# Masks ahead of the table's parts, level-2 rows copied by ScalarE, one spread and a weight product ahead of the first picks

## The edit

VectorE makes both masks before it waits for the table. The copy of the level-2 rows moves from VectorE to ScalarE, between `read_spread(3)` and `read_spread(4)`. TensorE does `fuse_w0()` and `spread(3)` before it waits for the table's parts, and `pick(1)` in one piece between `spread(4)` and `spread(5)`. The loads of `w1T` and `w2T` get a semaphore of their own, `embed_in`, so that `fuse_w0()` waits for `tokw` alone. VectorE's comparisons, choices and sums are put in another order; the reciprocal `recs` moves behind `read_k0(0)`. GpSimd sets `vs` to zero at its start. SyncE issues the load of `w1f` before it waits for `recs`.

```diff
@@ sync: loads
-                                   (w2T, "w2T", tokw_in), (w1T, "w1T", tokw_in)):
+                                   (w2T, "w2T", embed_in), (w1T, "w1T", embed_in)):
...
+            sp.dma_start(w1f[:], a["w1f"]).then_inc(ffnw_in, 16)
+
             sp.wait_ge(recs_in, 1)
             sp.dma_start(recrow[:, 0:HID]...)
             sp.dma_start(recrow[:, HID:HID + D]...)
-            sp.dma_start(w1f[:], a["w1f"]).then_inc(ffnw_in, 16)
@@ gpsimd
             nc.gpsimd.memset(table_probe[:], 0.0).then_inc(pool_set, 1)
+            nc.gpsimd.memset(vs[:], 0.0).then_inc(pool_set, 1)
...
-            pool.wait_ge(onehot_in, HALVES * NCH)
-            nc.gpsimd.memset(vs[:], 0.0).then_inc(pool_set, 1)
@@ scalar
             read_spread(3)
+            act.wait_ge(pick_in, 1)
+            nc.scalar.copy(rows2[:], PS[:, pick_bank(0), 0:2 * ROWLEN]).then_inc(rows2_in, 1)
             read_spread(4)
             read_spread(5)
-            act.wait_ge(tokw_in, 48)
+            act.wait_ge(tokw_in, 16)
@@ vector
+            make_mask(1, mask1, mask1_in)
+            make_mask(0, mask0, mask0_in)
+
             dve.wait_ge(tab_in, 16)
...
             nc.vector.tensor_tensor(out=tabparts[:, 2], ...).then_inc(tabparts_in, 1)
-            find_spread(1, both halves)
-            make_mask(1, mask1, mask1_in)
-            find_spread(2, both halves)
-            dve.wait_ge(pick_in, 1)
-            nc.vector.tensor_copy(rows2[:], picked(0)).then_inc(rows2_in, 1)
-            make_mask(0, mask0, mask0_in)
-            choose1()
-            find_spread(3, both halves)
-            choose0(2)
-            find_spread(4, both halves)
-            sum1()
-            choose0(3)
-            find_spread(5, both halves)
-            sum0(2)
-            dve.wait_ge(alphas_in, 16)
-            nc.vector.reciprocal(recs[:], recs[:]).then_inc(recs_in, 1)
-            choose0(4); sum0(3)
-            dve.wait_ge(text_in, 16)
-            statistics(0); sum0(4); variance(0); choose0(5); add_epsilon(0); sum0(5)
+            find_spread(1), find_spread(2), find_spread(3), both halves each
+            choose1()
+            find_spread(4, both halves)
+            choose0(2)
+            sum1()
+            find_spread(5, both halves)
+            sum0(2); choose0(3); sum0(3)
+            dve.wait_ge(text_in, 16)
+            statistics(0); choose0(4); variance(0); sum0(4); add_epsilon(0); choose0(5); sum0(5)
             normalise(0)
...
             read_k0(0)
             nc.vector.tensor_copy(identb[:], ident).then_inc(ident_in, 1)
+            dve.wait_ge(alphas_in, 16)
+            nc.vector.reciprocal(recs[:], recs[:]).then_inc(recs_in, 1)
@@ tensor
             def fuse_w0():
-                pe.wait_ge(tokw_in, 48)
+                pe.wait_ge(tokw_in, 16)
             def embed2():
                 ps = next_small("y2T")
                 wait_small("t2T")
+                pe.wait_ge(embed_in, 32)
...
             spread(2)
+            fuse_w0()
+            spread(3)
             pe.wait_ge(tabparts_in, 1)
             pick(0, 2)
-            spread(3)
-            pick(1, 1, range(0, 3))
             spread(4)
-            pick(1, 1, range(3, 6))
+            pick(1, 1)
             spread(5)
-            pick(1, 1, range(6, CHUNK))
-            fuse_w0()
             pick(2, 0)
```

More of the change, by code:

```diff
@@ L216, in build @@
         idxrow_in, blk_in, tab_in, const_in, idxcol_in = sem("idxrow_in"), sem("blk_in"), sem("tab_in"), sem("const_in"), sem("idxcol_in")
-        tokw_in, text_in, alphas_in, scale_in, interp_in, wqkv_in, y2rest_in = sem("tokw_in"), sem("text_in"), sem("alphas_in"), sem("scale_in"), sem("interp_in"), sem("wqkv_in"), sem("y2rest_in")
+        tokw_in, embed_in, text_in, alphas_in, scale_in, interp_in, wqkv_in, y2rest_in = sem("tokw_in"), sem("embed_in"), sem("text_in"), sem("alphas_in"), sem("scale_in"), sem("interp_in"), sem("wqkv_in"), sem("y2rest_in")
         wo_in, ffnw_in, ffnw2_in, recs_in, recrow_in = sem("wo_in"), sem("ffnw_in"), sem("ffnw2_in"), sem("recs_in"), sem("recrow_in")
@@ L580, in _ @@
             nc.vector.tensor_tensor(out=tabparts[:, 2], in0=tabrest[:], in1=tabparts[:, 1], op=ALU.subtract).then_inc(tabparts_in, 1)
+            for c in (1, 2, 3):
+                for half in range(HALVES):
+                    find_spread(c, half)
+            choose1()
             for half in range(HALVES):
-                find_spread(1, half)
-            make_mask(1, mask1, mask1_in)
+                find_spread(4, half)
+            choose0(2)
+            sum1()
             for half in range(HALVES):
-                find_spread(2, half)
-            dve.wait_ge(pick_in, 1)
-            nc.vector.tensor_copy(rows2[:], picked(0)).then_inc(rows2_in, 1)
-            make_mask(0, mask0, mask0_in)
-            choose1()
-            find_spread(3, 0)
-            find_spread(3, 1)
-            choose0(2)
-            find_spread(4, 0)
-            find_spread(4, 1)
-            sum1()
-            choose0(3)
-            find_spread(5, 0)
-            find_spread(5, 1)
-            sum0(2)
-            dve.wait_ge(alphas_in, 16)
-            nc.vector.reciprocal(recs[:], recs[:]).then_inc(recs_in, 1)
-            choose0(4)
+                find_spread(5, half)
+            sum0(2)
+            choose0(3)
             sum0(3)
@@ L605, in _ @@
             statistics(0)
+            choose0(4)
+            variance(0)
             sum0(4)
-            variance(0)
+            add_epsilon(0)
             choose0(5)
-            add_epsilon(0)
             sum0(5)
```

## The computation

```python
# tokenizer, for patch sizes p = 1, 2, 4 with index lists idx0, idx1, idx2
t = patches(x, p)[:, idx_p]                       # gather along a Hilbert curve
y_p = t.reshape(B, tokens_p, 16 * p * p * 3) @ W_p.T + b_p      # 256, 64, 16 tokens
h = concat([y_1, interp_linear(y_2, 256), interp_linear(y_4, 256)]) @ Wf.T + bf
h = concat([h, txt], axis=1)                      # 384 x 192
# attention, 12 heads of 16, softmax over the QUERY axis
h = h + attention(layernorm(h), Wq, bq, Wk, bk, Wv, bv, Wo, bo)
# feed-forward, 768 hidden, activations and weights rounded to integers in -8..7
xq = round(clip(layernorm(h) / alpha_a1.mean(), -8, 7)); wq1 = round(clip(w1 / alpha_w1, -8, 7))
x1 = clip(gelu(xq @ wq1.T * alpha_w1 * alpha_a1.mean() + b1), -10, 10)
hq = round(clip(x1 / alpha_a2.mean(), -8, 7)); wq2 = round(clip(w2 / alpha_w2, -8, 7))
h = h + hq @ wq2.T * alpha_w2 * alpha_a2.mean() + b2
```

## Baseline

| what | value |
| --- | --- |
| device time, median of 3 runs | 71.74 us (69.6 to 73.43) |
| the profiled execution | 69.6 us |
| its span on the slowest core, core 6 | 67.4 us (all cores 66.9 to 67.4) |
| granted clock of TensorE, by core | 0.965 to 1.000 |
| busy: TensorE, VectorE, ScalarE, GpSimd | 84%, 74%, 59%, 31% |

### Profiler output for the unedited kernel

How to read it: one execution, slowest core, us unless ns; L and a number is a source line. 1 busy time by engine, 2 the same in 40 slices (tenths; PEclk the granted TensorE clock), 3 DMA queues, 4 the chain that set the end, 5 groups by cost and what they waited for, 6 DMA issues and landing times.

```text
span 67.4 us, 1711 instructions; the slowest of 8 cores (66.9 to 67.4 us)
## 1 busy us (share of the span) xinstructions
PE 56.9 (84%) x652; PEld 33.5 (50%) x652; DVE 49.7 (74%) x148; ACT 39.7 (59%) x110; POOL 20.8 (31%) x42
## 2 busy tenths in 40 slices
PE   5993999989998999999999998399999958867600
PEld 2362998989557774653333312122489714523300
DVE  3339957999948416848999599979997897199640
ACT  3429693111333544989989883999999333695000
POOL 2000000024116000429998056658111075600120
PEclk9999999999999999999999999999999999999655
DMA  0778973000496056500000000000000000000013
GB/s 0 71 200 222 171 191 120 0 10 2 95 290 145 5 75 212 209 33 0 5 0 0 10 0 0 0 0 0 0 0 0 10 0 0 0 0 0 0 58 117
DMA packets 2775, 3.79 MB, mean 56 GB/s; under 512 B 836, under 2 KB 2190, under 8 KB 2768
## 3 DMA queue, kind: packets, MB, share of 16 engines
q1 hardware_dynamic: 2624, 3.66, 22.4%
q10 hardware_dynamic: 144, 0.03, 0.3%
HBM read 3.39 MB, written 0.30 MB: 55 GB/s over the span
## 4 chain that ended last, share of the span: by engine, by line
PE 52%; DVE 23%; ACT 11%; DMA 5%; issue 3%; SPq 1%; DVEq 0%
PE PS L950 12%; PE PS L757 10%; ACT probs L421 8%; PE PS L876 5%; DMA tabrow<-in_tab 5%; PE PS L779 4%; PE PS L958 4%; PE PS L859 3%; DVE hhi L710 3%; DVE negmax L635 3%; PE PS L865 3%; PE PS L742 2%; DVE w1q L575 2%; ACT probs L448 2%; DVE hq L714 2%
## 5 line engine op out<-in xcount | busy, mean ns | idle before, releaser
L421 ACT ACTIVATE probs<-PS,negmax 128x384 f32<-128x384 f32 x36 | 20.4, 583 | 3.0 <-DVE negmax L635 3.0
L635 DVE TENSOR_REDUCE negmax<-PS 128x1 f32<-128x384 f32 x36 | 18.2, 546 | 4.0 <-PE PS L950 3.6
L950 PE MATMUL PS<-qh,kh 32*128 32x384 f32 (+1 forms) x72 | 11.1, 533 | 1.7 <-ACT probs L421 1.6
L779 PE MATMUL PS<-const-float32-0.0 128*128 128x512 bf16 x22 | 7.5, 472 | 1.5 <-PEq L1137 0.8
L757 PE MATMUL PS<-tabparts,probs 128*128 128x48 bf16 x252 | 7.6, 183 | 1.2 <-DVE tabparts L580 1.2
L757 PEld LDWEIGHTS PS<-tabparts,probs 128*128 128x128 bf16 x252 | 7.1, 96 | 1.7 <-DVE tabparts L580 1.3
L950 PEld LDWEIGHTS PS<-qh,kh 32*128 32x128 f32 (+1 forms) x72 | 3.7, 182 | 8.4 <-ACT probs L421 7.5
L421 ACT ACTIVATION_READ_ACCUMULATOR probs<-PS,negmax 128x1 f32 x36 | 7.4, 206 | 0.0
L361 ACT CAST probs<-PS 128x1024 bf16<-128x1024 f32 (+1 forms) x6 | 5.2, 908 | 3.0 <-PE PS L742 3.0
L283 POOL TENSOR_TENSOR rstd<-vareps,minushalf 128x1 f32<-128x1 f32 x6 | 3.2, 559 | 7.2 <-DVE vareps L545 4.3
L309 POOL MEMSET vs<- 128x1152 f32 x1 | 1.1, 1068 | 13.8 <-DVE probs L492 13.8
(11 more groups left out here) (124 smaller groups left out, 91.4 us busy)
## 6 DMA issues: line engine op xcount, KB each, us to landing
w1f<-in_w1f SPq DMA_DIRECT2D x1, 576.0 KB, 4.9
w2f<-in_w2f SPq DMA_DIRECT2D x1, 576.0 KB, 6.8
wqkv<-in_wqkv SPq DMA_DIRECT2D x1, 528.0 KB
raw<-recrow SPq DMA_DIRECT2D x1, 288.0 KB, 4.8
scl<-in_scl SPq DMA_DIRECT2D x1, 202.0 KB, 4.4
w2T<-in_w2T SPq DMA_DIRECT2D x1, 192.0 KB
wo<-in_wo SPq DMA_DIRECT2D x1, 192.0 KB, 6.8
out<-result SPq DMA_DIRECT2D x1, 192.0 KB, 2.1
```

Source lines behind the costliest of these rows:

```text
L421: nc.scalar.activation(probs[:, u], PS[:, SCORE_BANK[u % RING], 0:S], ACT.Exp, bias=negmax[:, u:u + 1], accum_out=sums[:, u:u + 1]).then_i ...
L635: nc.vector.tensor_reduce(out=negmax[:, u:u + 1], in_=PS[:, SCORE_BANK[u % RING], 0:S], axis=AX.X, op=ALU.max, negate=True).then_inc(max_i ...
L779: mm(PS[:, bank, :], zero.broadcast_to([128, 128]), zero.broadcast_to([128, 512]), start=True, stop=True)
L950: mm(PS[:, SCORE_BANK[u % RING], 0:S], kh[rows, g, keys], qh[rows, g // 2, :], start=True, stop=True).then_inc(scores_in, 1)
```

## Expected

TensorE's chain of waits was taken to bound the first 25 us; 0.92 us moved into its idle time leaves about 0.9 us saved, median 71.74 to 70.8 us. Predicted was 69.8 us, between 68.3 and 71.7.

## Measured

Change in run time: +6.7%.

| what | before | after |
| --- | --- | --- |
| device time, median of 12 runs | 71.87 us (69.6 to 73.61) | 75.15 us (74.34 to 76.7) |
| ratio, undisturbed executions against each other | | 1.067 (1.058 to 1.075) |
| the profiled execution | 69.6 us | 75.81 us |
| spans of the eight cores | 66.9 to 67.4 us | 70.0 to 73.6 us |
| granted clock, by core | 0.965 to 1.000 | 0.915 to 0.966 |

The ratio isn't the quotient of the medians, because executions in which some cores were slowed are left out of it on both sides. Every core lost: the quickest core of each of the 12 executions after had a span of 69.7 to 71.2 us.

The account below looks back on a forecast made before the run.

Parts of the forecast that it names:

- the forecast's sum: Whole kernel: about 0.9 us of the 67.4 us span saved, 1.3%, taking the median of 71.74 us to 70.8 us.
- I follow the 0.92 us through picks, embedding and mixing to the scores: TensorE, table's parts to scores: the 0.92 us saved carries through, scores starting near 24.1 instead of 25.0 us.
- The change fills both holes: Before the table's parts: 0.92 us of work fills TensorE's 1.16 us idle; masks of 0.69 and 0.2 us fill VectorE's 0.99.
- About 0.9 us should remain: Behind the start of the scores: order unchanged, so about 0.9 us of the 67.4 us span stays saved, 1.3%.
- The late broadcast of the reciprocals: GpSimd's weights: reciprocals back some microseconds late hold up scaled values and TensorE's contexts, giving 72.5 us; slower overall 0.10.
- a tie: GpSimd's first weight product: reciprocals return near 29.2 us, wanted at 29.1 us; clipping of the weights has some 3 us slack.
- the strongest way to a slower time: GpSimd's weights, late by the broadcast, hold back TensorE's in-order contexts; loss exceeds gain, 72.5 us; slower overall 0.10.

## Looking back

### Why the prediction was wrong

Forecast were 69.8 us, in a range of 68.3 to 71.7, and a small gain; measured were 75.15 us and a ratio of 1.067 (1.058 to 1.075).

TensorE's instructions come into the engine by DMA, in blocks that the DMA view lists as packets of kind "instruction". "Stop" stands below for a pause of TensorE that the profile names "issue", because no wait that it shows explains it; it comes where the next block begins, and "border" stands for that place.

**The main cause** is a part of the change that the forecast's sum didn't price at all: the load of `w1f`, 576 KB, moved from 16.5 us to 7.4 us, straight behind the 528 KB of `wqkv`. It puts off the block of instructions that TensorE needs near 13 us. TensorE stands still for 2.4 to 3.5 us in the middle of the level-2 embedding, a small product, on every core; the kernel before stood there for 0.3 us on three cores. With that load alone put back the changed kernel was level with the kernel before (1.001, 0.996 to 1.006); with that load alone moved in the kernel before the time rose by 5.9% (5.0 to 6.9%). With half of it moved the stop fell from a median of 2.80 to 1.60 us. With eight more products at the start of the instruction list the stop moved seven products ahead in the work, out of the embedding and into the pick, where nothing is waited for.

**The rest of the loss is clock.** Behind the stop the granted clock is at the lower of its two levels, 1.2 instead of 2.4 GHz, for 3.4 us on seven cores and 6.8 us on the eighth (mean 0.69 in 17 to 22 us on the slowest core), and a pick of 48 products takes 2.10 instead of 1.38 us. From 14 to 17 us TensorE had been busy for 0.70 us on that core. Over the eight cores the scores start 3.85 us later on average, of which the longer stop makes 2.77 us. Three cores of the profiled execution got half a clock once more, from about 47.5 us on, two of them for 3.4 us and the slowest for 6.8 us (0.62 on the slowest core in 46 to 55 us). That made the slowest span 73.6 us, where the quickest was 70.0 us. Kernels without the long stop show that second drop on a core or two as well, so it isn't shown that the stop brings it about.

**The step that failed** in the forecast was "I follow the 0.92 us through picks, embedding and mixing to the scores". It took TensorE's instructions for always at hand and put the moved load of `w1f` at nothing, without a reason; instead the instructions came late and TensorE stood for 2.4 to 3.5 us. The trace of the kernel before held a sign of it. In the chain that ended last there is a piece inside the same product, on the slowest core (start, duration):

```profile
13.45 0.29 issue
```

The instruction packet of the kernel before started at 10.8 to 11.6 us, just before the loads ran out, and TensorE reached the border some 2 to 3 us later. There was next to no slack there, neither for more bytes nor for a TensorE that comes earlier.

**"The change fills both holes"**, the idle times of TensorE ahead of the table's parts and of VectorE ahead of the table, was half right. On TensorE the hole ahead of the table's parts was 0.74 to 1.38 us, and the 0.92 us of work moved into it; the time from the first to the third pick (the products of the one-hot matrices with the table) fell from 3.47 to 2.40 to 2.56 us. But the first pick itself came later, by 0.52 us on average. One reason is on TensorE: on the slowest core the spread that was moved ahead of it had to wait for ScalarE's copy of an earlier spread, and the pick started at 7.22 us, though the parts were done at 6.72. The other is on VectorE. Its hole of 0.99 us was that of the slowest core. A hole of that size (0.97 to 1.35 us) is there only on the four cores on which the small load of `blk` (a constant that VectorE converts first) lands early, near 2.8 us. Where it lands near 4.0 us, as on the other four, the hole is 0.07 to 0.32 us, and the masks (0.79 us) put the table's parts off by 0.5 to 0.6 us. With the load of `w1f` late and the masks put back, the parts were done by 7.19 us on every core; with the masks ahead, by 7.86. In all the embedding started 0.36 us earlier on average, not 0.92.

**"About 0.9 us should remain"** of the span was wrong for this change, and near as a size for another. With `w1f` late, masks back and the 528 KB of `wqkv` held back too, there was no stop on any core, the scores started 0.77 us earlier on average, and the median span of a core was 66.4 instead of 67.4 us; a gain in the kernel's time, which the slowest core sets, isn't shown. With `w1f` alone late the scores started 0.13 us earlier on average and the time was level. The masks and the wait for the block, which still came behind `wqkv`, can account for the rest; their shares weren't measured.

**The late broadcast of the reciprocals**, named both as a tie and as the strongest way to a slower time (72.5 us), was no cause. With `w1f` late GpSimd waited for it by up to 3.39 us, to 31.7 us on that core, where the forecast had it back near 29.2 us: the return was placed too early. But it had more slack than the tie allowed for, since the time from the first score to the end stayed at 42.05 us on that core.

**The numbers and the chances**: the forecast's own sum took the median to 70.8 us, 1.3% less; the 69.8 us named in the end, and 0.46 for a gain of over 2%, go beyond that sum without a term for it. 0.10 for slower by over 2% was too small for a change that reorders 576 KB of loads.

The Trainium skill, "Runtime: NRT & Kernel Launch", section "Instruction fetch mechanics", says that an engine's instructions are refilled in blocks of 16 KiB, 256 instructions, over a DMA queue of the sequencer's own, and that the cost of a border is mostly hidden. The trace agrees on the size of a block: packets of 0.02 MB, five on queue q8 in the run. An estimate from that page for TensorE's 652 products and 652 weight loads is 1,304 / 256 = 5.1 blocks, near the five, though it leaves out TensorE's waits and whatever is loaded before the start. That the cost is mostly hidden fits the other borders, at which no such stop appears; at this one it isn't hidden, 2.4 to 3.5 us here. The same skill, "DMA: Bandwidth & Descriptors", section "Queues, rings and completion order", says that a DMA engine takes turns between queues packet by packet. By that rule one block would wait for little more than the packet in hand. In the changed kernel it started 0.0 to 1.3 us before the last packet of the loads ended, and 2 to 3 us later with 576 KB more. It isn't tied to the end of the whole queue either: with the eight added products it started 2.8 and 3.1 us before that end on two cores. At which point of the way it waits isn't shown.

### What to carry to other kernels

A load that is moved ahead isn't free because nobody waits for it and the queue has room: in a long unrolled kernel the engines' own instructions come in by DMA too (here five packets of 0.02 MB on one queue), and large loads hold them up. Look for short pieces named "issue" in the middle of a row of equal products, and for the packet of kind "instruction" that starts 2.2 to 2.7 us before TensorE goes on; no large load should be in flight there. Read a hole that is to be filled on all cores, not on the slowest one alone, since a small load's landing can open or close it.

### What the runs showed of the hardware

- An instruction block of 0.02 MB starts 2.2 to 2.7 us before TensorE goes on. With no large load in flight it started at 9.1 to 9.8 us, with 528 KB ahead at 10.8 to 11.6 us, with 288 KB more at 11.1 to 12.9 us, with 576 KB more at 13.1 to 14.5 us.
- The border is a place in the list: behind 217 products and 218 weight loads in the kernels before and after, behind 218 and 218 with eight products added at the start.
- The load of `blk`, 7.2 KB, lands near 2.8 us on four cores and near 4.0 us on the other four, in the same execution of the kernel before.
- After stops of 2.4 to 3.5 us TensorE ran at half clock for 3.4 us on seven cores and 6.8 us on one, so that a stop costs more than its length. Of shorter stops, two of 0.91 and 1.17 us were followed by half clock and one of 1.30 us wasn't.
